# Cross attention on eight cores: x loaded by row chunks, keys and values in plain float32

**Trace summary.** How to read it: one execution, slowest core, us unless ns; L and a number is a source line. 1 busy time by engine, 2 the same in 40 slices (tenths; PEclk the granted TensorE clock), 3 DMA queues, 4 the chain that set the end, 5 groups by cost and what they waited for, 6 DMA issues and landing times.

```text
span 64.4 us, 1688 instructions; the slowest of 8 cores (63.4 to 64.4 us)
## 1 busy us (share of the span) xinstructions
PE 56.4 (88%) x602; PEld 43.9 (68%) x602; DVE 46.1 (72%) x128; ACT 37.8 (59%) x90; POOL 27.3 (42%) x46
## 2 busy tenths in 40 slices
PE   3990986499999999999999999999999999999820
PEld 2740613156948574699888899998798898986710
DVE  4000003779972999999799999699999995798940
ACT  5300010688999759896295874854799779623200
POOL 4982000068102924255707865069355696520000
PEclk9999999999999999999999999999999999999999
DMA  0898989999899830004164000200000000200022
GB/s 0 237 121 210 234 223 290 310 248 254 274 289 342 271 124 0 0 8 173 51 178 120 0 0 26 76 10 0 0 5 0 0 10 0 102 10 0 0 98 106
DMA packets 4560, 7.08 MB, mean 110 GB/s; under 512 B 1080, under 2 KB 2872, under 8 KB 4552
## 3 DMA queue, kind: packets, MB, share of 16 engines
q1 hardware_dynamic: 4552, 6.97, 38.5%
HBM read 5.99 MB, written 0.98 MB: 108 GB/s over the span
## 4 chain that ended last, share of the span: by engine, by line
PE 63%; DMA 9%; DVE 8%; issue 7%; SPq 5%; POOL 2%; ACT 1%; DVEq 0%; POOLq 0%
DMA c_raw<-in_c_rows 9%; PE b_bank L664 7%; PE t_bank L703 6%; PE b_bank L672 5%; PE s_bank L694 5%; PE a_bank L720 4%; PE r L563 3%; PE r L503 2%; PE r L749 2%; PE a_bank L593 2%; PE b_bank L593 2%; PE a_bank L576 2%; PE s_bank L628 2%; PE r L504 2%; POOL p_lo L453 2%
## 5 line engine op out<-in xcount | busy, mean ns | idle before, releaser
L453 POOL TENSOR_TENSOR p_lo<-pA,p_hi 124x512 f16<-124x512 f32 x8 | 9.4, 1174 | 7.9 <-ACT p_hi L921 5.0
L1068 DVE CAST c_hi<-c_raw 128x128 bf16<-128x128 f32 (+1 forms) x2 | 0.6, 290 | 9.1 <-DMA c_raw<-in_c_rows 9.1
L416 POOL TENSOR_TENSOR c_l<-cT,c_h 128x256 fp32r<-128x256 f32 x2 | 1.5, 733 | 12.2 <-ACT c_h L861 12.2
L913 ACT ACTIVATE pB<-t_bank 128x512 f32<-128x512 f32 x8 | 4.4, 594 | 1.9 <-PE t_bank L650 1.8
L1121 DVE TENSOR_REDUCE maxB<-s_bank 128x4 f32<-128x512 f32 x8 | 5.3, 685 | 0.3 <-PE s_bank L628 0.2
L1121 DVE TENSOR_REDUCE maxA<-s_bank 128x4 f32<-128x496 f32 x8 | 5.1, 668 | 0.2
L1154 DVE TENSOR_TENSOR shift<-s_bank,maxA 128x496 f32<-128x496 f32 x8 | 5.2, 666 | 0.0
L703 PE MATMUL t_bank<-ident,shift 128*124 128x128 f32 x32 | 4.9, 280 | 0.0
L921 ACT ACTIVATE p_hi<-t_bank 124x512 f16<-124x512 f32 x8 | 4.8, 603 | 0.0
L918 ACT ACTIVATE pA<-t_bank 124x512 f32<-124x512 f32 x8 | 4.8, 596 | 0.0
L861 ACT ACTIVATE m_parts<-r 128x96 bf16<-128x96 f32 x2 | 0.5, 241 | 7.2 <-PE r L520 7.2
(11 more groups left out here) (186 smaller groups left out, 189.2 us busy)
## 6 DMA issues: line engine op xcount, KB each, us to landing
x<-in_x SPq DMA_DIRECT2D x4, 256.0 KB, 9.6
xT<-in_xT SPq DMA_DIRECT2D x4, 192.0 KB, 5.4
out<-y SPq DMA_DIRECT2D x4, 160.0 KB, 1.8
wq<-in_wq SPq DMA_DIRECT2D x3, 176.0 KB, 4.8
cT<-in_cT SPq DMA_DIRECT2D x2, 256.0 KB, 7.4
wqT<-in_wqT SPq DMA_DIRECT2D x1, 512.0 KB, 7.3
wout<-in_wout SPq DMA_DIRECT2D x1, 480.0 KB, 9.0
vw<-vw_parts SPq DMA_DIRECT2D x3, 160.0 KB, 3.7
```

The lines of the kernel that those rows point to most:

```text
L453: g.tensor_tensor(m.p_lo[0:SE, u, :, :], m.pA[0:SE, u, :, :], m.p_hi[0:SE, u, :, :], ALU.subtract).then_inc(s.p_split, 1)
L913: nc.scalar.activation(m.pB[:, u, :, :], blocks(m.t_bank[u], S, PAIRS), ACT.Exp).then_inc(s.expB_made, 1)
```

**Timings so far.**

| | before |
|---|---|
| measured, median of 2 | 67.53 us (66.66 to 68.39) |
| profiled execution | 66.13 us |
| its span on the slowest core | 64.4 us |
| TensorE busy | 56.4 us (88%) |
| VectorE busy | 46.1 us (72%) |
| ScalarE busy | 37.8 us (59%) |
| GpSimd busy | 27.3 us (42%) |
| DMA, share of 16 engines' span | 38.5% |

**Computes.**

```python
query = x @ Wq                                  # x (32, 128, 320), Wq (320, 320)
keyt, valt = enc @ Wk, enc @ Wv                 # enc = ctx[:, :124] (32, 124, 192)
hs = mha(query, keyt, valt)                     # 8 heads of 40, softmax over 124 keys  ("A")
ca = ctx[:, 124:]                               # the last 4 rows
ca_q1 = einsum('btc,th->bch', ca, Wq_ca)[:, linspace(0, 191, 128)]
ca_hs1 = mha(ca_q1, x, x)                       # second attention, x as keys and values ("B")
ca_hs2 = mha(ca_hs1 @ Wq, ca @ Wk_ca, ca @ Wv_ca)   # third, over 4 keys ("C")
out = (hs + ca_hs2) @ Wout + b_out + x
```

**Patch.** x comes by chunks of 128 rows of its transpose, each chunk for all four batches (the first one in two transfers), between the parts of Wq. The rows of c for attention B are issued later. Keys and values are products of the loaded float32 tensors themselves: the rounding of Wk, Wv and the contexts and the making of their residues are gone, with the memsets for them. The last 64 rows of the contraction use the two halves of the array for two products at once. Keys of a pair of batches come in one stage; values come in two. The value pieces have a buffer for each batch. The order of stages is new on TensorE, ScalarE, VectorE and GpSimd.

```diff
-    m.xT = sb("xT", [128, B, NX, S])
+    m.xT = sb("xT", [128, NX, B, S])
...
             sp.dma_start(m.wq[:, 0, :], wq[:, 0, :]).then_inc(s.wq_loaded[0], 16)
-            sp.dma_start(m.xT[:, 0, :, :], xT[0]).then_inc(s.xT_loaded[0], 16)
+            sp.dma_start(m.xT[:, 0, 0:2, :], xT[0:2, :, 0, :].rearrange("b p s -> p b s")).then_inc(s.first_xT_loaded, 16)
+            sp.dma_start(m.xT[:, 0, 2:B, :], xT[2:B, :, 0, :].rearrange("b p s -> p b s")).then_inc(s.xT_loaded[0], 16)
+            sp.dma_start(m.xT[:, 1, :, :], xT[:, :, 1, :].rearrange("b p s -> p b s")).then_inc(s.xT_loaded[1], 16)
             sp.dma_start(m.wq[:, 1, :], wq[:, 1, :]).then_inc(s.wq_loaded[1], 16)
-            sp.dma_start(m.xT[:, 1, :, :], xT[1]).then_inc(s.xT_loaded[1], 16)
             sp.dma_start(m.wq[:, 2, :], wq[:, 2, :]).then_inc(s.wq_loaded[2], 16)
+            sp.dma_start(m.xT[:, 2, :, :], xT[:, :, 2, :].rearrange("b p s -> p b s")).then_inc(s.xT_loaded[2], 16)
+            sp.dma_start(m.cT[:, 0, :, :], cT[0]).then_inc(s.cT_loaded[0], 16)
+            sp.dma_start(m.wk[:, 0:NC * H].rearrange("p (k d) -> p k d", k=NC), wk).then_inc(s.wk_loaded, 16)
             sp.dma_start(m.const[:, :], const).then_inc(s.const_loaded, 16)
-            sp.dma_start(m.xT[:, 2, :, :], xT[2]).then_inc(s.xT_loaded[2], 16)
             sp.wait_ge(s.c_zeroed, 1)
             for slot in range(2):
                 at = SLOT * slot + D
                 sp.dma_start(m.c_raw[at:at + NM * T, :, :], c_rows).then_inc(s.c_loaded, 16)
-            sp.dma_start(m.xT[:, 3, :, :], xT[3]).then_inc(s.xT_loaded[3], 16)
-            sp.dma_start(m.cT[:, 0, :, :], cT[0]).then_inc(s.cT_loaded[0], 16)
-            sp.dma_start(m.wk[:, :, :], wk).then_inc(s.wk_loaded, 16)
...
-            def project_values(b):
...
+            def begin_values(b):
+
+                bank, at = v_bank[b], (b % 2) * S
...
+                mm(bank[0:SE, 0:H], m.cT[:, b // 2, 0, at:at + SE], m.wv[:, 0, :], start=True, stop=False)
+
+            def finish_values(n):
+
+                for u in range(2):
+                    mm(v_bank[2 * n + u][0:SE, 0:H], m.cT[slot_rows(u), n, NC - 1, u * S:u * S + SE],
+                       m.wv[slot_rows(u), NC - 1, :], start=False, stop=True).then_inc(s.v_made, 1)
...
+            def project_keys(n):
+
+                pe.wait_ge(s.cT_loaded[n], 16)
...
+                def whole(ch):
+                    for half in range(2):
+                        for j in range(2):
+                            last = mm(k_bank[n][half][slot_rows(j), ch * 2 * S:(ch + 1) * 2 * S],
+                                      key_weights(slice(0, 128), 0, 4 * half + 2 * ch + j), m.cT[:, n, 0, :],
+                                      start=(ch == 0), stop=(ch == 1))
+                        if ch == 1:
+                            last.then_inc(s.k_made, 1)
+
+                whole(0)
+                for ch in range(2):
+                    for half in range(2):
+                        for j in range(2):
+                            mm(k_bank[n][half][slot_rows(j), ch * 2 * S:(ch + 1) * 2 * S],
+                               key_weights(slot_rows(half), NC - 1, 4 * half + 2 * ch + j),
+                               m.cT[slot_rows(half), n, NC - 1, :], start=(ch == 1), stop=(ch == 0))
+                whole(1)
...
             keep_warm(WARM_UP)
-            project_queries(0, 0)
-            project_queries(0, 1)
             project_queries(1, 0)
-            project_queries(1, 1)
-            finish_queries(0)
             project_queries(2, 0)
             project_queries(3, 0)
-            transpose_queries(0)
+            project_queries(0, 0)
             project_queries(2, 1)
+            project_queries(1, 1)
+            project_queries(0, 1)
+            finish_queries(0)
             project_queries(3, 1)
             finish_queries(1)
+            transpose_queries(0)
+            project_keys(0)
             scores_B(0)
-            project_keys(0, 0, m.t_bank[0])
-            project_keys(0, 1, m.t_bank[1])
+            begin_values(0)
+            begin_values(1)
             last_rows()
-            project_values(0)
             transpose_maxima(0)
+            finish_values(0)
             turn_last_rows()
             scores_A(0)
```

Later in TensorE's list, the end of it for the third and fourth batch:

```diff
+            scores_A(3)
+            put_out_high(1)
             transpose_maxima(3)
-            scores_A(3)
+            apply_probs_A(2, 0)
             shifted_scores_B(3)
-            put_out_high(1)
+            apply_probs_A(2, 1)
+            transpose_scores_A(3, 0)
+            apply_probs_B(3)
+            transpose_scores_A(3, 1)
             put_out_low(1)
             put_out_C(1)
-            transpose_scores_A(3, 0)
-            apply_probs_A(2, 0)
-            apply_probs_B(3)
-            transpose_scores_A(3, 1)
-            apply_probs_A(2, 1)
             scores_C(3)
-            transpose_probs_C(2)
             transpose_hs(2)
             apply_probs_A(3, 0)
             apply_probs_A(3, 1)
             put_out_high(2)
+            transpose_probs_C(2)
+            transpose_hs(3)
             put_out_low(2)
-            transpose_hs(3)
             put_out_C(2)
```

More of the change, by code:

```diff
@@ L109, in tensors @@
     m.kT = sb("kT", [128, B // 2, PAIRS, 2 * S])
[L110 to L114, removed]
+    m.v_nat = sb("v_nat", [S, B, H])
+    m.v_res = sb("v_res", [S, B, H])
+    m.v_hi = sb("v_hi", [S, B, HEADS, D + 1], bf16)
+    m.v_mid = sb("v_mid", [S, B, HEADS, D + 1], bf16)
+    m.v_lo = sb("v_lo", [S, B, HEADS, D + 1], bf16)
     m.q_nat = sb("q_nat", [128, B, HEADS, SLOT])
@@ L167, in sem @@
         return sm
-    s.xT_loaded = [sem(f"xT_loaded{b}") for b in range(B)]
+    s.xT_loaded = [sem(f"xT_loaded{k}") for k in range(NX)]
+    s.first_xT_loaded = sem("first_xT_loaded")
     s.x_loaded = [sem(f"x_loaded{b}") for b in range(B)]
@@ L331, in xattn_kernel @@
         p3T_bank = [m.a_bank] * (B - 2) + [m.s_bank[0]] * 2
+        k_bank = [(m.t_bank[0], m.t_bank[1]), (m.r0, m.r1)]
+        v_bank = [m.r0, m.r1, m.r0, m.r1]
         hsT_bank = [m.r1] * (B - 1) + [m.r0]
@@ L395, in _ @@
             pool.wait_ge(s.ident_bf_made, 1)
-            g.memset(m.wk_l[SLOT:128, NC - 1, :, :].bitcast(f32), 0.0).then_inc(s.wk_zeroed, 1)
+            g.memset(m.wk[:, NC * H:NC * H + SLOT - D], 0.0).then_inc(s.wk_zeroed, 1)
             pool.wait_ge(s.wk_zeroed, 1)
-            for n, t in enumerate((m.wk_h[:, :, :, :], m.wk_l[:, 0:NC - 1, :, :], m.wk_l[0:SLOT, NC - 1:NC, :, :])):
-                g.memset(t[:, :, :, D:SLOT].bitcast(f32), 0.0).then_inc(s.wk_zeroed, 1)
-            pool.wait_ge(s.wk_zeroed, 4)
             for t, value in ((m.v_hi, 1.0), (m.v_mid, 0.0), (m.v_lo, 0.0)):
@@ L481, in _ @@
             value_residue(2)
-            add_bias(3)
+            value_residue(3)
+            split_probs_A(2, 0)
             low_values(2)
-            split_probs_A(2, 0)
-            value_residue(3)
             split_probs_A(2, 1)
@@ L498, in keep_warm @@
                        start=True, stop=True)
[L500 to L507, removed]
             def project_queries(b, k):
-                pe.wait_ge(s.xT_loaded[b], 16)
+                if k == 0 and b < 2:
+                    pe.wait_ge(s.first_xT_loaded, 16)
+                else:
+                    pe.wait_ge(s.xT_loaded[k], 16)
                 pe.wait_ge(s.wq_loaded[k], 16)
-                mm(q_bank[b][:, 0:H + HT], m.xT[:, b, k, :], m.wq[:, k, :], start=(k == 0), stop=False)
+                mm(q_bank[b][:, 0:H + HT], m.xT[:, k, b, :], m.wq[:, k, :], start=(k == 0), stop=False)
             def finish_queries(n):
+                pe.wait_ge(s.xT_loaded[NX - 1], 16)
                 pe.wait_ge(s.wq_loaded[NX - 1], 16)
@@ L519, in finish_queries @@
                     b = 2 * n + u
-                    mm(q_bank[b][:, 0:H + HT], m.xT[slot_rows(u), b, NX - 1, :], m.wq[slot_rows(u), NX - 1, :],
+                    mm(q_bank[b][:, 0:H + HT], m.xT[slot_rows(u), NX - 1, b, :], m.wq[slot_rows(u), NX - 1, :],
                        start=False, stop=True).then_inc(s.qm_made, 1)
-            def project_values(b):
[L524 to L532, removed]
@@ L534, in project_keys @@
-            def project_keys(n, half, bank):
+            def begin_values(b):
+                bank, at = v_bank[b], (b % 2) * S
+                pe.wait_ge(s.cT_loaded[b // 2], 16)
+                pe.wait_ge(s.wv_loaded, 16)
+                if b == 1:
+                    pe.wait_ge(s.q_copied, 2)
+                    pe.wait_ge(s.m_res_made, 2)
+                elif b == 3:
+                    pe.wait_ge(s.y_added, 1)
+                else:
+                    pe.wait_ge(s.qT_copied, b + 1)
+                mm(bank[0:SE, 0:H], m.cT[:, b // 2, 0, at:at + SE], m.wv[:, 0, :], start=True, stop=False)
@@ L536, in project_keys, with key_weights @@
+            def finish_values(n):
+                for u in range(2):
```

(215 more changed lines are left out.)

94 lines of the change are left out of this document (27 added, 67 removed).

**Effect.** New time over old: 1.0235, so slower.

The changed kernel is slower: 68.08 us median of 11 executions (67.64 to 69.3), against 66.7 us of 10 of the kernel before. The ratio is 1.0235, with a 95% interval of 1.0193 to 1.0276, so it is slower beyond the noise; whether by more than 2% the interval leaves open. In some executions a part of the chip runs at a lower clock and the time is some per cent longer; ratios and mean spans here leave these executions out.

The account below looks back on a forecast made before the run. TensorE was taken as the limit until about 56 us. Gains of 1.2 us in front, 0.8 in first key scores and 0.8 at the end, against 1.3 more float32 work, gave 67.5 to 66.0 us, range 64.4 to 67.7.

Parts of the forecast that it names:

- TensorE is the limit, so removed casts give nothing by themselves: From the first loads' end until about 56 us: TensorE's work and its idle time in front count; casts removed there give nothing.
- The float32 work, forecast at 1.3 us: Keys and values on TensorE: keys 4.8 to 5.8 us, values 3.0 to about 3.4; booked as 1.3 us more.
- 1.2 us less idle time in front: TensorE's front gaps of 1.82, 0.76 and 0.88 us shrink by 1.2 us, with 1 us of wait left before first queries.
- 0.8 us from engines that run ahead: First scores of keys: keys no longer wait for splitting of weights and contexts, leaving other engines ahead; 0.8 us gained.
- 0.8 us from the new order in the last 8 us: Kernel's end, where VectorE's chain sets the end: the new order of stages gains 0.8 us.
- The starting value: Time of the kernel before, from which the forecast subtracted its gains: 67.5 us.
- The way to the other side: Shorter runs of x hold first queries to 12 us, fronts equal, 1.4 us float32 work alone: 68.9 us; over 2% slower 0.15.

**Why the prediction was wrong.**

**The outcome and its main cause.** A gain of 1.5 us was predicted (66.0 us), and the kernel became 1.4 us slower (68.08 against 66.7 us). The main cause is that the change put 1.5 us of matmul work on TensorE, the engine that was already the limit (busy for 17.82 of 18.00 us in the middle of the span before, for 18.00 of 18.00 after), while the gains that were to pay for it didn't come. The float32 products of keys take 6.1 instead of 5.1 us, those of values 3.6 instead of 3.1 us. With 1.55 us of extra passes put alone into the kernel before, the mean span of the cores grew by 1.57 us, and the time by a factor of 1.0289; the change itself gave 1.0235. So the added work is enough for the slowdown.

It isn't the only thing in the change that costs. Four mean spans (all cores) put it together:

| | old order and loads | new order and loads |
|---|---|---|
| TensorE's old amount of work | 63.94 us, with splitting | 64.80 us, without splitting |
| about 1.5 us more work | 65.51 us, with splitting | 65.35 us, the changed kernel |

Down the left column the work costs 1.57 us. Along the lower row, all the rest of the change is worth 0.16 us, no more than the noise. But the costs don't add: along the upper row the new order and loads cost 0.86 us themselves, and down the right column the work costs only 0.55 us. With TensorE's old work the new order has 0.77 us of waits, for the stacked rows of c and for the split probabilities, that the longer float32 stages otherwise hide. So taking the float32 work out of the changed kernel would not have made it faster than before. The columns differ in splitting too, as the table says, and the kernel of the upper right computed keys and values from stand-ins for its inputs.

In the profiled executions, whose span grew by 1.2 us on the mean of the cores, the sum reads: 1.5 us from keys and values, 0.3 us from other work between the first keys and attention C's last product, 0.6 us back from an earlier start of the keys. The forecast was 1.3 us from keys and values, 1.2 us gained in front, 0.8 us by engines that run ahead, and 0.8 us by the new order at the end.

**"TensorE is the limit, so removed casts give nothing by themselves": this fits what was measured**, and it should have been carried through. ScalarE's busy time fell by 2.3 us and GpSimd's by 4.3 us, and the kernel was slower. No run removed the casts alone.

**The float32 work, forecast at 1.3 us: nearly right**, measured 1.5. Two float32 products of 64 output rows side by side took 0.505 us for 256 columns (four in 1.01 us by pairs), where 0.48 was assumed. One alone over the full array takes 0.59 us for 352 columns, so 0.43 for 256 by an estimate, and two would take 0.86: side by side is 1.7 times faster, not 2 times. The Trainium skill, "TensorE: Matmul & The Clock Gate", section "Measured speedup vs the span model", has three column tiles at 2.38 times; this trace agrees that tiles give less than their number.

**1.2 us less idle time in front: this step failed in part.** On the slowest core the gaps of 1.82, 0.76 and 0.88 us became 0.73 and 1.64 us, 1.1 us less, so the idle time there fell nearly as forecast. But the first product of x and Wq took 1.38 us there instead of 0.76. On the mean of eight cores the idle time in front fell by 0.7 us, and the first keys came 0.57 us earlier (attention B's first scores, 0.31 us, stand ahead of the keys in one kernel and behind them in the other; this is taken out). TensorE worked through the first chunk of four batches and then waited for Wq's second part, which had been put behind three transfers of x and landed at 9.8 instead of 6.4 us. The bytes were counted wrongly too: 0.9 MB, not 1.1, had to land before the first queries could be finished in the kernel before, against 1.3 MB in the changed one. And what was gained there did not last: with the old loads and the old order of the query products put back into the changed kernel, the mean span was 65.39 us instead of 65.35.

**0.8 us from engines that run ahead, booked for the first scores of queries and keys: this step failed.** It took the first keys to be waiting for the splitting on the other engines. In the kernel before they had no such wait: they followed attention B's first scores directly (these start at 15.38 us and take 0.21, the keys start at 15.59), so there was nothing to remove. The first scores of queries and keys ended 0.96 us later, not earlier (mean of eight cores). That is 0.5 us of longer keys and 1.1 us of values, since those of the second batch are made by then too, less the 0.57 us of the earlier start; nothing of the 0.8 us is in it.

**0.8 us from the new order in the last 8 us: this step failed** and was read from no row. From the last product that attention C's scores need to the end both kernels take 8.6 us. In the 6 us before, the changed kernel loses 0.45 us; there TensorE waits 0.15 us for an exponential of ScalarE, and what the rest is stays open.

**The starting value** was 0.8 us too high: 67.5 us was the median of two executions (66.66 and 68.39 us), and the median of ten is 66.7 us. From there the same sum gives 65.2 us, further from the outcome.

**The way to the other side** was named: the fronts equal, and the float32 work standing alone, for 68.9 us. From 66.7 us it gives 68.1 us, and 68.08 was measured. The agreement is partly luck: the fronts were not quite equal in the profiled executions (0.57 us), and other work took 0.3 us longer. The delay of the first queries came (they were finished at 12.8 us on the slowest core), but through Wq's second part and not through the shorter runs of x. This way had 15 chances in 100, as three gains of which the rows carried only a part stood against one cost that was counted pass by pass.

**A spread that is not in the sum.** Some cores have a mean granted clock of 0.96 to 0.98 over an execution. Counted over all executions, their mean span was 66.47 us in the changed kernel (9 of 96 core spans), that of the cores at 0.98 or more 65.29 us; in the kernel before it was 65.34 (18 of 216) and 63.93 us. So this comes about as often in both kernels and doesn't explain the difference, but it lengthens the slowest core's time beyond the mean span. What sets it off wasn't tried.

**What stays open:** float32 products in the old order without any splitting weren't tried, so what the removed splitting would be worth there isn't known. In the new order, splitting put back at about the old places took 78.08 us, through two waits of 2.5 us and a TensorE at half clock behind them, and so says nothing on this.

**What to carry to other kernels.**

Where one engine is busy without a break, count its work first, pass by pass, and book a gain elsewhere only if a wait that it removes can be pointed at in a row. A rewrite that takes work off idle engines and adds it to the full one can be a loss of the same size: here 1.55 us of work cost 1.57 us. The way back isn't as sure. When work is taken off the full engine, expect the next limit close by in a kernel whose lists were arranged tightly: 1.5 us spared gave 0.55 us. Earlier compute at the front counts only if the transfer that it needs next hasn't moved back. And a forecast starts from a measured time: the median of two executions was 0.8 us off here.

**What the runs showed of the hardware.**

With the splitting put back into the changed kernel, TensorE waited twice for 2.5 us. After the first wait its passes over 256 columns came 0.21 us apart instead of 0.12 for 2.5 us; after the second it had a granted clock of 0.50 for 10 us of nearly full work. The kernel took 10 us longer than the changed one, though TensorE's amount of work was like that of the kernel before. The same kind of drop appears in front in milder form. This is the row of granted clock (in tenths, 40 slices of the span) of the changed kernel with the old loads:

```profile
PEclk9999657999999999999999999999999999999999
```

There TensorE had waited 1.95 us for Wq's second part, and its next six float32 instructions took 3.71 us, where the kernel before, after a wait of 1.82 us, took 2.01 us for the same six.

A transfer landed by its place in the queue: Wq's second part, 176 KB both times, landed between 4.9 and 6.7 us on the eight cores where it stood third, and between 7.9 and 9.8 us where it stood fifth. The small rows of c (96 KB in two transfers) were first read by VectorE at 9.5 to 10.7 us in the kernel before, and at 14.1 to 15.2 us where their transfers had been put later. The spread between cores is as large as what was to be won: the first keys start between 13.44 and 14.95 us in one execution.
